# Keys before queries in the first stage, and the key rows loaded in five parts in the edge stage

**Trace summary.** The page is one execution under the profiler, slowest core; times in us unless marked ns, Lnnn a source line. Parts: engine busy times, 40 slices in busy tenths (PEclk is TensorE's granted clock), DMA queues, the critical chain, the costliest instruction groups (busy, mean ns, idle before and its releaser), DMA issues. The chain is left out here.

```text
span 2336.3 us, 39415 instructions
## 1 busy us (share of the span) xinstructions
PE 1794.7 (77%) x12108; PEld 1526.9 (65%) x12109; DVE 1235.3 (53%) x2534; ACT 910.0 (39%) x1933; POOL 1179.3 (50%) x1175
## 2 busy tenths in 40 slices
PE   5627987888755797799921888888868459999996
PEld 4425765666544575799921676676757459999996
DVE  6527977777758533111137887777737742222221
ACT  4325755555532243344424222222224243333442
POOL 1675777777730300344416777777750024444443
PEclk9858987878867798899965998998979569999998
DMA  4387655655544210577767666666640467777775
GB/s 123 104 187 170 168 156 153 156 151 156 153 114 110 55 45 23 165 199 198 198 165 213 226 224 227 218 221 218 228 150 12 145 213 197 196 197 196 196 199 143
DMA packets 224077, 383.46 MB, mean 164 GB/s; under 512 B 38181, under 2 KB 167748, under 8 KB 223764
## 3 DMA queue, kind: packets, MB, share of 16 engines
q1 hardware_dynamic: 158988, 243.83, 34.4%
q0 software_dynamic: 64160, 136.38, 23.5%
q10 hardware_dynamic: 840, 2.16, 0.3%
HBM read 287.62 MB, written 98.35 MB: 165 GB/s over the span
## 5 line engine op out<-in xcount | busy, mean ns | idle before, releaser
L785 POOL DMA_INDIRECT qr<-q_rows,src_t x405 | 396.5, 979 | 140.2 <-issue 121.6
L1935 POOL DMA_INDIRECT fr<-f_rows,src_i x381 | 360.8, 947 | 155.7 <-issue 110.6
L1955 PE MATMUL psP<-f_part,onehot 125*128 125x256 bf16 x2925 | 358.3, 286 | 82.7 <-DVE onehot L1981 82.5
L1955 PEld LDWEIGHTS psP<-f_part,onehot 125*128 125x128 bf16 x2925 | 297.6, 103 | 136.8 <-DVE onehot L1981 90.5
L867 PE MATMUL psK<-kp,oh_k 126*128 x1680 | 287.6, 328 | 88.6 <-DVE qr L935 51.4
L867 PEld LDWEIGHTS psK<-kp,oh_k 126*128 126x128 bf16 x1680 | 190.5, 113 | 181.7 <-issue 103.9
L1993 DVE SCALAR_TENSOR_TENSOR psA<-psA,same,fr 128x256 f32<-128x256 f32 x420 | 206.4, 491 | 89.7 <-DMA fr<-f_rows,src_i 57.9
L2065 ACT ACTIVATE acc<-psA 128x1280 f32<-128x1280 f32 x84 | 103.9, 1237 | 328.8 <-DVEq L1996 328.0
L1685 ACT ACTIVATE m1hT<-m1psH,m1par 128x128 f32<-128x128 f32 x448 | 128.1, 368 | 253.4 <-PE m1psH L1705 253.4
L1705 PEld LDWEIGHTS m1psH<-m1xT,m1w 128*128 128x128 f32 x1792 | 211.4, 194 | 2.8
L1705 PE MATMUL m1psH<-m1xT,m1w 128*128 128x128 f32 x1792 | 211.5, 277 | 0.0
(11 more groups left out here) (477 smaller groups left out, 2682.1 us busy)
## 6 DMA issues: line engine op xcount, KB each, us to landing
m1w<-in_L_ffn_W_dram SPq DMA_DIRECT2D x56, 1024.0 KB
run_rows<-acc SPq DMA_DIRECT2D x84, 640.0 KB, 3.5
m0w<-in_L_ffn_Wd_dram SPq DMA_DIRECT2D x32, 1024.0 KB, 5.4
loc<-locals_ SPq DMA_DIRECT2D x85, 157.5 KB
ea<-in_edge_attr_dram SPq DMA_DIRECT2D x84, 140.0 KB
w_all<-in_L_ffn_W_dram SPq DMA_DIRECT2D x8, 1024.0 KB
m1b<-in_L_ffn_b_dram SPq DMA_DIRECT2D x56, 128.0 KB, 3.0
qr<-q_rows,src_t POOLq DMA_INDIRECT x420
```

Of the source, the lines that this page charges most:

```text
L785: nc.gpsimd.indirect_dma_start(out=qr[:, n % GQ, u, :], out_offset=None, in_=q_rows, in_offset=bass.IndirectOffsetOnAxis(ap=src_t[:, n, u: ...
L1935: nc.gpsimd.indirect_dma_start(out=fr[:, n % GI, u, :], out_offset=None, in_=f_rows, in_offset=bass.IndirectOffsetOnAxis(ap=src_i[:, n * G ...
L1955: last = nc.tensor.matmul(psP[:, k % 2, 0:D], onehot[:, k % 2, t, :], f_part[:, c, t, :], start=(t == 0 and c == 0), stop=(t == T - 1 and ...
```

**Timings so far.**

| | us |
|---|---|
| median of 3 runs | 2336.9 (2335.23 to 2337.39) |
| the profiled execution | 2338.07 |
| its span in the trace | 2336.3 |
| first stage, to the first DMA issue of the edge stage | 129.3 |
| last gather of the edge stage starts at | 666.8 |

**Computes.**

```python
x = x + L0_gnn(_layernorm(x), edge_index=(src, dst), edge_attr_64, ...)
x = x + L0_ffn(_layernorm(x)[None], ...)[0]
x = x + L1_gnn(_layernorm(x), ..., src, dst)
x = x + L1_ffn(_layernorm(x)[None], ...)[0]

def _L0_gnn_ref(x, edge_index, edge_attr, Wq, Wk, Wv, We, Wo, bo):
    Q = (x @ Wq).reshape(N, NUM_HEADS, HEAD_DIM)
    K = (x @ Wk).reshape(N, NUM_HEADS, HEAD_DIM)
    ...
    src, tgt = (edge_index[0], edge_index[1])
    score = (Q[src] * K[tgt]).sum(axis=-1) * scale + edge_attr @ We
    m = jax.ops.segment_max(score, tgt, num_segments=N)
    ...
```

**Patch.**

- First stage: the keys are made before the queries on TensorE and ScalarE, and GpSimd scatters them before it gathers any query. Only one group of queries (`AHEAD`) is gathered in this stage, after the scatter and after all queries are stored; the edge stage gathers the other 83.
- `sel` and the ends are made before most of the normalisation. The number that PE looks up per tile goes to columns of one PSUM bank (`psP`) and is read once, in place of a small copy per tile. Both GpSimd subtractions below replace DVE ones, for the first two of the five groups of keys. ScalarE in place of VectorE copies the turned parameters.
- Edge stage: `kp` is loaded in five parts, not four; the first four groups wait for a part each, and the fifth group for the last part. The first loads of `loc` no longer wait for the groups before them. PE transposes the edge attributes of the next group before it finishes the scores of this one, and the first and the last turn are taken out of the loop.

```diff
-AHEAD = 3
+AHEAD = 1
...
-                store_q(0)
-                store_q(1)
                 sp.wait_ge(s_local, 2)
                 sp.dma_start(locals_[0:NK * G * E].rearrange("(k e) -> k e", k=NK), local_g[:]).then_inc(s_localst, 16)
                 sp.dma_start(locals_[NK * G * E:(NK + 1) * G * E].rearrange("(k e) -> k e", k=1), local_g[NK - 1:NK, :])\
                   .then_inc(s_localst, 16)
                 sp.dma_start(bases.rearrange("a (k u) -> (a k) u", u=BW), base_g[:]).then_inc(s_localst, 16)
-                for i in range(2, NG):
-                    store_q(i)
+                store_q(0)
                 sp.wait_ge(s_localst, 48)
                 sp.dma_start(base_i[:], bases).then_inc(s_base, 16)
+                for i in range(1, NG):
+                    store_q(i)
...
-                pool.wait_ge(s_srck, 1)
-                pool.wait_ge(s_qst, 32 * NG)
-
                 def gather(g):
 
                     for u in range(G):
@@ -376,15 +371,23 @@
                                                      in_offset=bass.IndirectOffsetOnAxis(ap=src_t[:, g, u:u + 1], axis=0))\
                           .then_inc(s_got[g], 16)
 
-                for g in range(AHEAD - 1):
-                    gather(g)
+                for i in range(2):
+                    pool.wait_ge(s_khi, i + 1)
+                    nc.gpsimd.tensor_tensor(k_r[:, i % 2], k_f[:, i % 2], k3[:, i * G:(i + 1) * G, 0, :], ALU.subtract).then_inc(s_krem, 1)
+                    pool.wait_ge(s_kmid, i + 1)
+                    pool.wait_ge(s_krem, i + 1)
+                    nc.gpsimd.tensor_tensor(k3[:, i * G:(i + 1) * G, 2, :], k_r[:, i % 2], k3[:, i * G:(i + 1) * G, 1, :], ALU.subtract)\
+                      .then_inc(s_klo, 1)
                 pool.wait_ge(s_pos, 1)
                 for t in range(T):
                     if t % G == 0:
                         pool.wait_ge(s_klo, t // G + 1)
                     nc.gpsimd.indirect_dma_start(out=k_rows, out_offset=bass.IndirectOffsetOnAxis(ap=pos_i[:, t:t + 1], axis=0),
                                                  in_=k3[:, t].rearrange("p c d -> p (c d)"), in_offset=None).then_inc(s_kst, 16)
-                gather(AHEAD - 1)
+                pool.wait_ge(s_srck, 1)
+                pool.wait_ge(s_qst, 32 * NG)
+                for g in range(AHEAD):
+                    gather(g)
                 pool.wait_ge(s_kst, 16 * T)
...
+                act.wait_ge(s_par_turned, 1)
+                for n, (a, b) in enumerate(((0, KC), (KC, KC + KD), (KC + KD, KC + 2 * KD))):
+                    nc.scalar.activation(exp_par[:, :, a:b], psP[:, par_at[n]:par_at[n] + par_rows[n]]
+                                         .rearrange("p (e c) -> p e c", e=X), ACT.Copy)
+                nc.scalar.activation(b1_0[:], psP[:, par_at[3]:par_at[3] + KC], ACT.Copy).then_inc(s_par_kept, 1)
...
+                    else:
+                        act.wait_ge(s_sel, 1)
...
+                apply_norm(0)
+                fetch_normed(0)
+                first_part(0)
+                apply_norm(1)
+                fetch_normed(1)
+                apply_norm(2)
+                middle_part(0)
+                fetch_normed(2)
+                first_part(1)
+                for i in range(3, NG):
                     apply_norm(i)
                     fetch_normed(i)
-                for i in range(NG):
-                    if i + 2 < NG:
-                        apply_norm(i + 2)
+                middle_part(1)
+                first_part(2)
+                first_part(3)
+                middle_part(2)
+                first_part(4)
+                middle_part(3)
+                fetch_queries(0)
+                middle_part(4)
+                for i in range(1, NG):
                     fetch_queries(i)
...
-                    nc.tensor.matmul(psR[0:P, t % 2, J:J + 1], at, p_num[:], start=True, stop=True).then_inc(s_row, 1)
+                    nc.tensor.matmul(psP[0:P, 2 * T + t:2 * T + t + 1], at, p_num[:], start=True, stop=True).then_inc(s_row, 1)
...
+                def rows(a, b):
+                    for t in range(a, b):
+                        dst_row(t)
+
                 turn_normed(0)
+                pe.wait_ge(s_w0, 32)
+                for t in range(G):
+                    key(t)
+                pe.wait_ge(s_par_kept, 1)
+                pe.wait_ge(s_sel, 1)
+                pe.wait_ge(s_num, 2)
+                rows(0, 6)
                 turn_normed(1)
-                pe.wait_ge(s_w0, 32)
-                EARLY = 2 * G
-                for t in range(T):
-                    query(t)
-                    if t >= EARLY:
-                        if t == EARLY:
-                            pe.wait_ge(s_sel, 1)
-                            pe.wait_ge(s_num, 2)
-                        dst_row(t - EARLY)
-                    if t % G == G - 1 and t // G + 2 < NG:
-                        turn_normed(t // G + 2)
-                pe.wait_ge(s_srcf, 1)
-                pe.wait_ge(s_par_kept, 1)
-                for u in range(G):
-                    last = nc.tensor.transpose(psP[0:ET, u * NK:(u + 1) * NK], src_gf[:, u * ET:(u + 1) * ET], ident[0:NK, 0:NK])
-                last.then_inc(s_srcT, 1)
-                pe.wait_ge(s_q0e, T + 2)
-                for n in range(EARLY):
-                    dst_row(T - EARLY + n)
-                    if n % 2:
-                        key(n // 2)
-                key(G)
+                rows(6, 10)
+                turn_normed(2)
+                rows(10, 17)
+                for t in range(G, 2 * G):
+                    key(t)
+                rows(17, 20)
+                turn_normed(3)
+                rows(20, T)
+                turn_normed(4)
                 pe.wait_ge(s_end, 1)
-                pe.wait_ge(s_srck, 1)
                 nc.tensor.matmul(psP[0:P, 0:T], shift[:], end_f[:], start=True, stop=True)
                 nc.tensor.matmul(psP[0:P, T:2 * T - 1], wrap[:], end_f[:, 0:T - 1], start=True, stop=True).then_inc(s_shift, 1)
-                key(G + 1)
+                key(2 * G)
                 pe.wait_ge(s_deg, 1)
                 nc.tensor.matmul(psP[0:P, 0:T], before[0:P, 0:P], has_in[:], start=True, stop=True)
                 nc.tensor.matmul(psP[0:P, T:2 * T], ones[0:P, 0:P], has_in[:], start=True, stop=True).then_inc(s_degpre, 1)
-                for t in range(G + 2, T):
+                for t in range(2 * G + 1, T):
                     key(t)
+                pe.wait_ge(s_srcf, 1)
+                pe.wait_ge(s_t0, NG)
+                for u in range(G):
+                    last = nc.tensor.transpose(psT[0:ET, 0, u * NK:(u + 1) * NK], src_gf[:, u * ET:(u + 1) * ET], ident[0:NK, 0:NK])
+                last.then_inc(s_srcT, 1)
+                pe.wait_ge(s_k0e, T + 2)
+                for t in range(T):
+                    query(t)
...
-                                                accum_out=end_f[:, t:t + 1])
-                        link(nc.vector.tensor_copy(part_n[:, t:t + 1], psR[0:P, t % 2, J:J + 1]))
-                        v.sem_inc(s_rowe, 1)
+                                                accum_out=end_f[:, t:t + 1]).then_inc(s_rowe, 1)
...
-                deviations(1, 3)
-                deviations(3, NG)
...
+                deviations(1, 3)
+                v.wait_ge(s_const, 10)
+                ends(range(3 * G))
+                deviations(3, NG)
+                ends(range(3 * G, T))
+                v.wait_ge(s_rowe, T + 2)
+                nc.vector.scalar_tensor_tensor(end_f[:], psP[0:P, 2 * T:3 * T], float(J), end_f[:], ALU.mult, ALU.add).then_inc(s_end, 1)
+                degrees()
+                places()
+                v.wait_ge(s_klo, 2)
+                second_part(2)
                 v.wait_ge(s_src, 32)
                 nc.vector.tensor_copy(src_gf[:], src_g[:]).then_inc(s_srcf, 1)
+                third_part(2)
...
+                second_part(3)
+                third_part(3)
                 v.wait_ge(s_srcT, 1)
-                nc.vector.tensor_copy(src_t[0:ET, 0:NK], psP[0:ET, 0:J].rearrange("p (u k) -> p k u", u=G)).then_inc(s_srck, 1)
-                ends(range(T - 2 * G, T))
-                nc.vector.scalar_tensor_tensor(end_f[:], part_n[:], float(J), end_f[:], ALU.mult, ALU.add).then_inc(s_end, 1)
-                degrees()
-                second_part(0)
-                places()
-                third_part(0)
-                second_part(1)
-                third_part(1)
-                for i in range(2, NG):
-                    second_part(i)
-                    third_part(i)
-
-
+                nc.vector.tensor_copy(src_t[0:ET, 0:NK], psT[0:ET, 0, 0:J].rearrange("p (u k) -> p k u", u=G)).then_inc(s_srck, 1)
+                second_part(4)
+                third_part(4)
...
-            K_GROUPS = (0, 1, 2, 3)
+            K_GROUPS = (0, 1, 2, 3, 4)
             K_ENDS = [min(KB, g * G * ET // R + CB) for g in K_GROUPS[1:]] + [KB]
...
```

(129 more changed lines are left out.)

**Estimate beforehand.** GpSimd's queue of indirect DMAs was taken as the bound: +13 - 15 - 18 + 7 = -13 us, plus 2 us gained from shorter waits, ending its stream near 653 instead of 668; forecast 2322 us, range 2311 to 2333.

**After the run.** New time over old: 0.9948, so faster.

| | before | after |
|---|---|---|
| median, five executions each (us) | 2337.39 (2335.23 to 2339.51) | 2324.91 (2322.18 to 2328.25) |
| ratio, 95% interval | 1 | 0.9948 (0.9931 to 0.9965) |
| span of the trace (us) | 2336.3 | 2324.8 |
| places known, `pos_i` starts (us) | 81.29 | 65.90 |
| first scatter starts | 85.99 | 66.41 |

12.5 us faster by the medians. The lines that answer to those of before: the timeline of the first stage after (start, duration, engine, line, operation; in brackets the idle time before and its releaser),

What follows compares the result with a forecast made beforehand.

Steps and rivals of the forecast that it cites:

- What bounds the part: From first scatter to last gather: GpSimd's queue of indirect DMAs hardly pauses, from 86.0 to 666.8 us.
- the scatter starts earlier: First stage: places, paced by query products, known at about 68 us; first scatter then, not at 86.0: -18 us.
- the wait for the query stores: Between scatter and first gather: stores end at about 113 us, some 7 us after the scatter would: +7 us.
- ten gathers moved behind the scatter: GpSimd's gathers that ran ahead of the scatter now follow it, at 1.29 us each: +12.9 us.
- the stall that the fifth key part takes away: Edge stage: 15.4 us stall with the ring full goes, as group four no longer needs the whole tail's keys: -15 us.
- length of the scatter: First scatter to last on GpSimd: the prediction's sum has no term for it, entered as 0.
- shorter waits elsewhere: Shorter waits elsewhere in the edge stage: 2 us more gain, added to the sum of the other terms.

**Why the prediction was right, and where it was not.**

The change makes the keys first, scatters them earlier, gathers one group of queries ahead instead of three, and loads the keys of the edge stage in five parts. It was predicted at 2322 us and measured at 2324.9, from 2337.4.

- **What bounds the part: right.** It was said that GpSimd's indirect DMAs, the scatter of the keys and the gathers of queries behind it, set the pace up to the last gather. In the trace after they do: 420 gathers in 540.8 us, 3.3 us of it stalls in the edge stage.
- **The main cause of the outcome: the scatter starts earlier.** Predicted 18 us, measured 19.6 (85.99 to 66.41 us). Of this, 11.6 us are given back before the first gather, and the edge stage starts 8.6 us earlier. With the new first stage alone, and the edge stage of before, the kernel took 2330.5 us against the 2337.9 of the kernel before in the same comparison. The reason given was that the places of the nodes had been paced by the query products. The traces show more than that. The 0/1 matrix `sel`, from which the places are looked up, is begun 13.3 us earlier (14.42, not 27.72 us), TensorE's first look-up comes 14.7 us earlier and the places 15.4. The other 4.2 us come from the keys: before, GpSimd gathered until 83.7 us and then waited for the third part of the first keys, which VectorE ended at 85.0 us; now that part is ready before the places, and GpSimd has no gathers ahead of the scatter. Whether the order on TensorE alone, without the earlier `sel`, would have brought any of it was not run; nor was the saved copy per tile.
- **The mis-sized term: the wait for the query stores.** Predicted 7 us behind the scatter, measured 11.9. The estimate was that the stores end at about 113 us. Their issue in fact ended earlier, at 107.7 us, since the last query was fetched at 100.8 and not at about 108; but the first gather, which their landing released, started at 118.3 us. The estimate had no time for the landing. With the stores and this wait taken out, the kernel took 2315.5 us, 9.4 less than the changed one, so the term is on the path.
- **The step that failed in its reason: +12.9 us for ten gathers moved behind the scatter, and -15 us for the stall that the fifth key part takes away.** Their sum, -2 us, was about right (-0.9 measured from the first gather behind the scatter to the last, stalls included), but they are not two effects. A gather can't start before its place in the ring of eight groups is free. The ten gathers run ahead filled the ring earlier, and GpSimd then stood until group 3 was freed. Setting the run-ahead to one group in the kernel before, and nothing else, left group 3 freed at 198.2 us, where it had been at 199.0, cut GpSimd's waits for the ring from 18.6 to 1.8 us and left the time at 2339.1 against 2337.9 us. The new edge stage alone, fifth part included, left a wait of 12.2 us and gave 3.8 us.
- **Why the fifth part gave so little.** In the changed kernel it brought the fourth expansion of keys to 53.9 us after the stage's first DMA issue, where it had been at 63.3. But VectorE makes the one-hot rows of the next group before it multiplies the present one, and the locals for that (which key row each edge takes) are queued behind the last of the keys, before as after. Before, keys and locals were both there at about 192.7 us. After, the keys were there at 174.6 us and VectorE waited 15.15 us for the locals, to 184.4; group 3 was freed 68.4 us after the first issue, against 69.7 before. With the locals queued ahead of the fifth part, in the kernel before with the new edge stage, the reduction that frees group 3 started 4.9 us after the expansion and not 11.5; yet the time was 2332.9 us against 2334.1 without this swap, no difference beyond the intervals, for GpSimd then waited 5.5 to 6.1 us for each of the groups 2, 3 and 4. The Trainium skill, "DMA: Bandwidth & Descriptors", section "Queues, rings and completion order", states that on each DMA engine the descriptors of a ring are consumed in order; the late locals agree with it.
- **What the number owes to luck.** Up to the last gather the prediction had 15 us, the traces show 7.7. Term by term, predicted and measured: first scatter -18 and -19.6, length of the scatter 0 and +1.1, wait behind it +7 and +11.6, gathers and stall -2 and -0.9, shorter waits elsewhere -2 and nothing. The last term had no row behind it, and no run shows it. That 2324.9 us came so near to 2322 is owed to 4 to 5 us more behind the last gather, in code that the change leaves alone (the whole program gained 12.5 and, in a second comparison, 11.0 us). They are seen in all five traces with the new edge stage, and their cause was not found.

**What to carry to other kernels.**

Before a stall and the work that ran ahead of it are entered as two terms, ask which event ends the stall: if that event does not depend on the run-ahead, the two are one term, and only the event's own time counts. When a load is split so that a consumer can start earlier, look for what the next consumer needs and where in the queue that stands. A store that gates a gather costs until it lands, not until it is issued.

**What the runs showed of the hardware that was not expected.**

A VectorE subtraction of 125 x 25 elements, 0.19 us in the kernel before, took 2.44 us while GpSimd ran one of the two subtractions that the change gives it. The timelines of before and after:

```profile
80.13 0.19 DVE L600 TENSOR_TENSOR idle<-node_f,pre 125x25 f32<-125x25 f32 x1
```

```profile
62.27 0.18 DVE L621 TENSOR_TENSOR pre<-pre,psP 125x25 f32<-125x25 f32 x1
62.49 2.44 DVE L622 TENSOR_TENSOR idle<-node_f,pre 125x25 f32<-125x25 f32 x1
...
62.28 2.61 POOL L379 TENSOR_TENSOR k<-k_r,k 125x1280 bf16<-125x1280 f32 x1 [10.00 <-ACT k L457]
```

It ended at 64.93 us and GpSimd's operation at 64.89, and it was 2.44 or 2.45 us in the three other traces with this first stage. It stands on the way to the places, but GpSimd was itself busy until 64.89, so that at most 1.5 us of it, the wait before the first scatter, can have counted. The operation just before it, one of whose inputs is in PSUM, took 0.18 us, but it had begun 0.01 us before GpSimd's. The Trainium skill, "SBUF — State Buffer", section "Who interferes with whom", says that a VectorE instruction with two SBUF inputs contends with a GpSimd instruction that reads SBUF, and that the one that starts second blocks until the first ends; the trace agrees.
